# The second layer's attention logits in 64-row tiles, two tiles side by side

### Which function is being tuned?

```python
qkv = (x @ qkv_w.T + qkv_b).reshape(B, T, 3, 16, 16).transpose(2, 0, 3, 1, 4)
q, k, v = qkv[0], qkv[1], qkv[2]                      # 16 heads of 16
logits = jnp.einsum('bhqd,bhkd->bhqk', q, k) / SCALE  # SCALE = 4
dist = jnp.abs(pos[None, :] - pos[:, None])
logits = logits - softplus(decay_alpha)[:, None, None] * dist[None]
attn = jax.nn.softmax(logits, axis=-1)
out = jnp.einsum('bhqk,bhkd->bhqd', attn, v)
out = out.transpose(0, 2, 1, 3).reshape(B, T, D) @ out_w.T + out_b
```

### Which lines change?

A unit is now two heads of one group of four heads: 64 rows of a half, 328 columns, 16 units for a sample. The mask `gmask` repeats after four heads, so `kb` holds 4 copies of a half instead of 8, and its two row groups serve two units, which are issued one after the other at tile positions (0, 0) and (64, 0). The banks are 4, 5 and 2 in turn; queries move to bank 0 and the row sums to bank 3. The ring has eight buffers and turning runs four units behind. The other steps are placed at other units.

```diff
-        UNITS1 = [(half, t, n, min(3, HH - n)) for half in range(KC) for t in range(NT) for n in range(0, HH, 3)]
+        UNITS1 = [(half, t, g, n) for half in range(KC) for t in range(NT) for n in range(0, GH, 2) for g in range(2)]
         NU1 = len(UNITS1)
+        RING = 8
+        LAG = 4
+        LOGITS = [(4, 5, 2)[u % 3] for u in range(NU1 - 1)] + [5]
+        FREED = [u - max([w for w in range(u) if LOGITS[w] == LOGITS[u]] or [w - NU1 for w in range(NU1) if LOGITS[w] == LOGITS[u]]) - 1 for u in range(NU1)]
...
             def logits1(b, p, u):
-                half, t, n, w = UNITS1[u]
+
+                half, t, g, n = UNITS1[u]
+                rows = slice(64 * g, 64 * g + 64)
                 if u == 0:
                     pe.wait_ge(s_q1, 2 * b + 2)
-                if u % (NU1 // 2) == 0:
-                    pe.wait_ge(s_kb, 2 * b + half + 1)
-                since(pe, s_min, NU1 * b + u - 1)
-                mm(bank[4 + u % 2][0:TT, 0:w * T], q1[p][:, half, t * TT:(t + 1) * TT], kb[p][:, half, n:n + w, :],
-                   start=True, stop=True).then_inc(s_sps, 1)
+                    pe.wait_ge(s_kb, b + 1)
+                since(pe, s_min, NU1 * b + u - FREED[u])
+                mm(bank[LOGITS[u]][0:TT, 0:2 * T], q1[p][rows, half, t * TT:(t + 1) * TT], kb[p][rows, half, n:n + 2, :],
+                   start=True, stop=True, tile_position=(64 * g, 0)).then_inc(s_sps, 1)
...
             def step1(b, p, first=False, second=False, final=False):
 
-                for u in range(NU1):
+                for u in range(0, NU1, 2):
+
                     logits1(b, p, u)
+                    logits1(b, p, u + 1)
...
-                    if u >= 2:
-                        turn_probs(b, u - 2)
-                    elif not first:
-                        turn_probs(b - 1, NU1 - 2 + u)
+                    for w in (u - LAG, u + 1 - LAG):
+                        if w >= 0:
+                            turn_probs(b, w)
+                        elif not first:
+                            turn_probs(b - 1, NU1 + w)
...
             def least(b, u):
...
-                since(dve, s_ptps, NU1 * b + u - 3)
+                since(dve, s_ptps, NU1 * b + u - RING + 1)
...
-            for half in range(KC):
-                v.tensor_tensor(kb[0][:, half, :, :], ksb1[:, half:half + 1, :].to_broadcast([P, HH, T]),
-                                hmask[:, :].unsqueeze(2).to_broadcast([P, HH, T]), ALU.mult).then_inc(s_kb, 1)
+            v.tensor_tensor(kb[0], ksb1.unsqueeze(2).to_broadcast([P, KC, GH, T]),
+                            gmask[:, :].unsqueeze(1).unsqueeze(3).to_broadcast([P, KC, GH, T]), ALU.mult).then_inc(s_kb, 1)
```

More of the change, by code:

```diff
@@ L13 @@
 HH = HEADS // KC
+GH = HH // 2
 PC = 6
@@ L75, in early_fusion_kernel @@
         hmask = sb("hmask", [P, HH])
+        gmask = sb("gmask", [P, HH // 2])
         cmask = sb("cmask", [TT, 2, CH], i32)
@@ L220, in early_fusion_kernel @@
         pT = [carve(NT, HH, T) for i in range(2)]
-        ring = [carve(3, T) for i in range(4)]
         q1 = [carve(KC, T) for i in range(2)]
@@ L232, in early_fusion_kernel @@
         ednf = edn[:, :, :].rearrange("p j n -> p (j n)")
-        kb = [ednf[:, i * KC * HH * T:(i + 1) * KC * HH * T].rearrange("p (c h t) -> p c h t", c=KC, h=HH) for i in range(2)]
+        kb = [ednf[:, i * KC * GH * T:(i + 1) * KC * GH * T].rearrange("p (c k t) -> p c k t", c=KC, k=GH) for i in range(2)]
+        ring = [ednf[:, FFC * GN + i * 2 * T:FFC * GN + (i + 1) * 2 * T].rearrange("p (k t) -> p k t", k=2) for i in range(8)]
         hid.append(ednf[:, 0:FFC * GN].rearrange("p (j n) -> p j n", j=FFC))
@@ L361, in _ @@
                 sp.dma_start(rawdown[n], a["edn"][:, n, :, :]).then_inc(s_down, 16)
-            for dst, src in ((arow, "alpha"), (b1c, "b1"), (b2c, "b2")):
+            for dst, src in ((arow, "alpha"), (b1c, "b1"), (b2c, "b2"), (gmask, "gmask")):
                 sp.dma_start(dst[:, :], a[src]).then_inc(s_l1c, 16)
@@ L700, in _ @@
             pe.wait_ge(s_w1in, 64)
-            pe.wait_ge(s_l1c, 16 * 7)
+            pe.wait_ge(s_l1c, 16 * 8)
             def turn1(b):
@@ L721, in queries1 @@
             def queries1(b):
[L722 removed]
+                pe.wait_ge(s_k1, b + 1)
                 for o in range(KC):
@@ L725, in queries1 @@
                         for i, (kw, kx) in enumerate(PRODUCTS):
-                            last = mm(bank[2][:, o * T:(o + 1) * T], wqp[:, c, o * P:(o + 1) * P, kw], xnTp[:, kx, c, :],
+                            last = mm(bank[0][:, o * T:(o + 1) * T], wqp[:, c, o * P:(o + 1) * P, kw], xnTp[:, kx, c, :],
                                       start=(c == 0 and i == 0), stop=(c == KC - 1 and i == 2))
@@ L754, in turn_probs @@
                 for kt in range(NT):
-                    for i in range(w):
-                        last = nc.tensor.transpose(bank[6 + u % 2][0:TT, (kt * w + i) * TT:(kt * w + i + 1) * TT],
-                                                   ring[u % 4][0:TT, i, kt * TT:(kt + 1) * TT], ident[0:TT, 0:TT])
+                    for j in range(2):
+                        last = nc.tensor.transpose(bank[6 + u % 2][0:TT, (kt * 2 + j) * TT:(kt * 2 + j + 1) * TT],
+                                                   ring[u % RING][0:TT, j, kt * TT:(kt + 1) * TT], ident[0:TT, 0:TT])
                 last.then_inc(s_ptps, 1)
@@ L789, in mix1, with sums1 @@
                 last.then_inc(s_pv1, 1)
-            def sums1(b):
+            def sums1(b, final=False):
                 pe.wait_ge(s_rspread, b + 1)
+                pe.wait_ge(s_v1, b + 1 if final else b + 2)
                 for half in range(KC):
                     for t in range(NT):
-                        last = mm(bank[2][:, half * T + t * TT:half * T + (t + 1) * TT],
+                        last = mm(bank[3][:, half * T + t * TT:half * T + (t + 1) * TT],
                                   rspread[0:TT, t, half * P:(half + 1) * P],
@@ L811, in step1 @@
             def step1(b, p, first=False, second=False, final=False):
-                for u in range(NU1):
+                for u in range(0, NU1, 2):
                     logits1(b, p, u)
-                    if first and u == 1:
+                    logits1(b, p, u + 1)
+                    if first and u == 0:
                         shared_down(GR - 1)
                         pe.wait_ge(s_hsh, 2 * GR)
-                    if u >= 2:
-                        turn_probs(b, u - 2)
-                    elif not first:
-                        turn_probs(b - 1, NU1 - 2 + u)
+                    for w in (u - LAG, u + 1 - LAG):
[3 more added lines that the diff above has]
+                            turn_probs(b - 1, NU1 + w)
                     if not (first or second):
@@ L827, in step1 @@
                     if not first:
-                        if u == 3:
+                        if u == 4:
                             mix1(b - 1, 1 - p, 1)
-                        elif u == 5:
+                        elif u == 6:
                             sums1(b - 1)
-                        elif u == 7:
+                        elif u == 8:
                             project_out1(b - 1, 0)
-                        elif u == 8:
+                        elif u == 10:
                             project_out1(b - 1, 1)
@@ L838, in step1 @@
                             turn1(b + 1)
-                        elif u == 6:
+                        elif u == 8:
                             keys1(b + 1)
-                        elif u == 9:
+                        elif u == 12:
                             queries1(b + 1)
-                        elif u == 11:
+                        elif u == 14:
                             values1(b + 1, 0)
                             values1(b + 1, 1)
-                    if u == 10:
+                    if u == 12:
                         if first:
@@ L876, in ff_up @@
                 last.then_inc(s_fups, 1)
-            turn_probs(B - 1, NU1 - 2)
+            turn_probs(B - 1, NU1 - 4)
+            turn_probs(B - 1, NU1 - 3)
             pe.wait_ge(s_min, NU1 * B - 1)
             ff_up(0)
+            turn_probs(B - 1, NU1 - 2)
             turn_probs(B - 1, NU1 - 1)
@@ L884, in _ @@
             mix1(B - 1, 1, 1)
-            sums1(B - 1)
+            sums1(B - 1, final=True)
             router(B - 2)
@@ L1183, in queries1 @@
                 for o in range(KC):
-                    acte(q1[p][:, o, :], bank[2][:, o * T:(o + 1) * T], ACT.Identity, bias=nqb[:, o:o + 1],
+                    acte(q1[p][:, o, :], bank[0][:, o * T:(o + 1) * T], ACT.Identity, bias=nqb[:, o:o + 1],
                          scale=-1.0 / SCALE).then_inc(s_q1, 1)
             def probs(b, p, u):
-                half, t, n, w = UNITS1[u]
+                half, t, g, n = UNITS1[u]
                 if u == 0:
@@ L1192, in probs @@
                 act.wait_ge(s_min, NU1 * b + u + 1)
-                for i in range(w):
```

(76 more changed lines are left out.)

10 lines of the change are left out of this document (5 added, 5 removed).

### What did one profiled run look like?

One profiled execution on the slowest core, in us unless ns is written; L12 is line 12 of the kernel. 1 busy time (PEld: TensorE's weight loads), 2 busy tenths in 40 slices (PEclk: granted clock), 3 DMA queues, 4 the chain that ended last, 5 costly groups with the idle time before them and its releaser, 6 DMA issues.

```text
span 700.7 us, 13648 instructions
## 1 busy us (share of the span) xinstructions
PE 582.4 (83%) x4320; PEld 386.5 (55%) x4321; DVE 411.5 (59%) x1255; ACT 324.1 (46%) x992; POOL 322.3 (46%) x252
## 2 busy tenths in 40 slices
PE   5057889989986356899999978999999799988992
PEld 4044545556543234567777655566666566565771
DVE  0034687567763488445444276677886677748642
ACT  1045434445522134233333126788877578757330
POOL 3005666455440066598233497797679435002000
PEclk9667999899998596999999989999999899999997
DMA  3370000000005601322231100000110000000001
GB/s 125 112 262 25 2 20 19 2 20 19 19 21 193 266 1 30 143 77 82 75 73 39 44 21 20 21 11 22 31 32 11 21 10 0 11 12 10 6 29 44
DMA packets 25262, 34.69 MB, mean 50 GB/s; under 512 B 8614, under 2 KB 20696, under 8 KB 24444
## 3 DMA queue, kind: packets, MB, share of 16 engines
q1 hardware_dynamic: 17148, 21.35, 9.2%
q0 software_dynamic: 7488, 6.43, 4.1%
q10 hardware_dynamic: 576, 6.29, 2.3%
HBM read 24.65 MB, written 6.36 MB: 44 GB/s over the span
## 4 chain that ended last, share of the span: by engine, by line
PE 62%; DVE 15%; issue 6%; ACT 4%; DVEq 0%; ACTq 0%
PE bank L636 8%; PE bank L747 8%; PE bank L471 5%; PE bank L756 4%; PE bank L653 4%; PE bank L907 4%; PE bank L874 3%; PE bank L580 3%; PE bank L590 3%; PE bank L785 2%; ACT eup L1195 2%; PE bank L495 2%; PE bank L806 2%; PE bank L645 2%; DVE eup L1651 1%
## 5 line engine op out<-in xcount | busy, mean ns | idle before, releaser
L1195 ACT ACTIVATE eup<-eup,mn 82x164 f32<-82x164 f32 x256 | 107.7, 423 | 48.1 <-DVE mn L1651 48.1
L747 PE MATMUL bank<-edn,eup 128*82 128x492 f32 (+1 forms) x192 | 88.4, 543 | 4.5 <-DVE mn L1651 3.7
L1651 DVE CUSTOM_DVE_ANT_0 eup<-bank,qb 82x164 f32<-82x164 f32 x256 | 70.7, 320 | 36.3 <-PE bank L747 30.0
L756 PEld LDWEIGHTS bank<-ident,eup 82*82 82x82 f32 x512 | 44.5, 121 | 54.3 <-issue 35.6
L471 PE MATMUL bank<-qb,eup 128*82 128x328 f32 (+1 forms) x192 | 72.7, 487 | 1.2 <-DVE eup L1367 0.7
L1844 POOL TENSOR_TENSOR eup<-eup 128x82 f32<-128x82 f32 (+3 forms) x32 | 19.4, 637 | 97.3 <-DVE eup L1338 97.3
L636 PE MATMUL bank<-eup,tiles 128*128 x336 | 59.2, 326 | 0.8 <-issue 0.8
L1940 POOL DMA_INDIRECT tiles<-routed_out,slot x32 | 45.5, 1422 | 28.3 <-DMA routed_out<-tiles 19.6
L756 PE MATMUL bank<-ident,eup 82*82 82x82 f32 x512 | 53.3, 237 | 5.1 <-ACT eup L1195 3.3
L1195 ACT ACTIVATION_READ_ACCUMULATOR eup<-eup,mn 82x1 f32 x256 | 48.2, 188 | 0.0
L1367 DVE COPY_PREDICATED eup<-cmask,bank 41x328 f32<-41x328 int32 x64 | 33.8, 540 | 24.3 <-PE bank L471 22.1
(11 more groups left out here) (260 smaller groups left out, 1299.2 us busy)
## 6 DMA issues: line engine op xcount, KB each, us to landing
eup<-in_eup ACTq DMA_DIRECT2D x4, 1536.0 KB, 11.4
routed_out<-tiles SPq DMA_DIRECT2D x28, 128.0 KB, 1.7
x2T<-x2Ts SPq DMA_DIRECT2D x16, 164.0 KB, 4.6
eup<-in_w SPq DMA_DIRECT2D x2, 1024.0 KB, 5.7
eup<-in_edn SPq DMA_DIRECT2D x2, 768.0 KB, 9.8
tiles<-in_edn SPq DMA_DIRECT2D x2, 768.0 KB, 13.3
rows_in<-x2s SPq DMA_DIRECT2D x8, 164.0 KB
out<-h SPq DMA_DIRECT2D x8, 164.0 KB
```

The costliest lines, as they stand in the source:

```text
L747: mm(bank[4 + u % 2][0:TT, 0:w * T], q1[p][:, half, t * TT:(t + 1) * TT], kb[p][:, half, n:n + w, :], start=True, stop=True).then_inc(s_sp ...
L756: last = nc.tensor.transpose(bank[6 + u % 2][0:TT, (kt * w + i) * TT:(kt * w + i + 1) * TT], ring[u % 4][0:TT, i, kt * TT:(kt + 1) * TT], ...
L1195: ins = acte(ring[u % 4][0:TT, i, :], ring[u % 4][0:TT, i, :], ACT.Exp, scale=-1.0, bias=mn[:, col:col + 1], accum_out=rsum[p][:, col:col ...
L1651: ins = v.tensor_tensor_reduce(out=ring[u % 4][0:TT, i, :], in0=bank[4 + u % 2][0:TT, i * T:(i + 1) * T], in1=fade[t][:, half * HH + n + i ...
```

### What were the times without the change?

| | before |
|---|---|
| median of 3 runs | 699.44 us (698.15 to 703.47) |
| the profiled execution's own time | 702.86 us |
| span of the profiled execution | 700.7 us |
| PE (TensorE) busy | 582.4 us, 83% |
| DVE (VectorE) busy | 411.5 us, 59% |
| ACT (ScalarE) busy | 324.1 us, 46% |
| POOL (GpSimd) busy | 322.3 us, 46% |
| logits matmuls (L747), PE busy in all | 88.4 us, 192 records |
| the first and the last logits matmul start at | 419.0 and 614.6 us |

### Did it help?

New time over old: 1.098, so slower.

The changed kernel takes 772.97 us (median of 4 runs, 763.55 to 779.2) against 700.88 us (4 runs); the ratio is 1.098, 95% interval 1.087 to 1.110. It is 72 us slower.

A forecast was written before the change was run, and what follows sets the result against it. TensorE bounded the second layer's attention; the limit would move to VectorE and ScalarE. A sample falling from 23.54 to 20.8 us saves 22 us over 8, the mask product 2, a longer drain costs perhaps 2: 677 us, range 664 to 694.

The forecast's parts named there:

- TensorE bounded the attention before: Second layer's attention: TensorE sets the pace, working 24.74 us of a 25 us stretch, 23.3 us of a 23.54 us sample.
- two 64-row tiles run side by side: Second layer's logits: the two tiles of a pair run at once, so a sample pays 5.9 us in place of 11.0.
- the column tiles of the value product: Value product, taken as evidence of overlap: 32 records of 164 columns pass in 1.25 us, about a quarter of the in-a-row price.
- The size of that gain: Second layer's logits on TensorE: 5.1 us less a sample, leaving TensorE 18.2 us.
- the ring of eight and the lag of four leave them room: Second layer's attention: VectorE and ScalarE, each about 19.3 us a sample, become the limit with room; step put at 20.8 us.
- The way to the other side: Second layer's logits: tiles don't overlap or a bank wait splits pairs, 0.9 us dearer a sample, about 705 us; slower 0.06.
- won't vanish: Second layer's attention: waits between three engines remain, so a sample was put at 20.8 us against engines at about 19.3.
- The mask product: First sample, VectorE ahead of the first logits: two products of 2.1 us are halved, saving 2 us.
- the two more copies on each engine: VectorE and ScalarE each copy 8 turned tiles instead of 6, adding 0.3 us a sample.

The follow-up runs named there:

- one shift alone: Changed kernel with the next sample's norm, VectorE's router copy, ScalarE's residual copy and TensorE's output projection moved to other units: 776.28 us, ratio 1.099.
- the other 19 us: Changed kernel with only ScalarE's copy of a turned unit made one unit earlier, four behind instead of five: 754.04 us, ratio 1.071.

### Why was the prediction wrong?

It forecast 677 us, faster, and the kernel takes 773. The main cause is the new fixed order of the work: TensorE waits for results of ScalarE and VectorE that stand at the same unit or one behind it, its idle time in the attention goes from 11.8 to 49.3 us, and the low clock that comes with the gaps makes the rest dearer. Moving those steps, and nothing else, took the kernel from 773 to 722 us, 51 of the 72 us back. Beside it stands a second cost that ate the gain of the overlap: the 64-row tiles, which cost time at each change of form and come with a lower clock.

- That TensorE bounded the attention before was right: 23.4 of 23.5 us busy in a sample, 24.74 of 25.
- That two 64-row tiles run side by side was right, though it was concluded from the column tiles of the value product: a pair's four records pass in 0.78 us, and the next work starts 0.72 us behind the pair's start, where two full-row tiles hold the engine for 1.10 us.
- The size of that gain was wrong. The forecast was 5.1 us a sample, from busy time per tile (1.00 and 0.74 us), which counts the tail that the next matmul overlaps. From start to next start the old tiles cost 0.83 us (492 columns) and 0.55 us (328), so 8 x 0.83 + 4 x 0.55 = 8.8 us a sample; the new pairs cost 8 x (0.72 + 0.10 for the change of form ahead of them) = 6.6 us. The gain is 2.3 us a sample, 18 us in all, before the clock. Busy time times clock over the attention says about the same (an estimate): 16 us less work, against 38 us more that the low clock added.
- The step that failed worst was "the ring of eight and the lag of four leave them room", with 20.8 us put for a sample, VectorE and ScalarE as the limit. A sample took 33.75 us. Ring and lag say how much data may wait between the engines; they don't loosen the order in which each engine works. TensorE's turn of an odd unit needed a copy that ScalarE makes only behind the exponentials of the unit before the pair (24.5 us of waits in 30 places); its output projection, its turn of the next sample and its router needed steps that VectorE or ScalarE do in the same pair of units (9.6, 4.2 and 3.9 us). In the old kernel these stood at least one unit apart, and no such sum was over 3.7 us.
- The granted clock was left out of the forecast altogether. It fell from 0.98 to 0.81 over the attention. Part follows from the gaps: with full rows in place of the tiles and the gaps left in (41.6 us idle) it was 0.92, and with the order mended as well 0.98 again. Part comes with the tiles: with them it was 0.93 in the mended order, and in the old kernel, where only the form of the matmuls was changed and TensorE waited less (5.7 us idle), it stood at 0.50 for 30 and for 35 us while TensorE was busy nearly all the time (30.00 and 34.65 us). That kernel took 747 us against 703. The Trainium skill, TensorE: Matmul & The Clock Gate, Part 1 (The HAM clock gate), says that the clock is set by how busy the engine has recently been. The gaps fit that; the 35 us at 1.2 GHz, through which the trace has the engine busy, do not, and there the measurement decides.
- The way to the other side that the forecast named was tiles that don't overlap, 705 us. They do overlap, and the time is 68 us beyond that: the waits among three engines, named only as "won't vanish", were the way that came true.
- The mask product was right, one of 1.7 us for two of 2.1, and so were the two more copies on each engine.

How much each part costs depends on the other. Taking the tiles out gave 16 us with the waits in place and 7 us (not resolved) once the steps were moved, while tiles issued one at a time cost 44 us in the old order and 64 us in a one-unit version of the new one. With full rows and mended order (715 us) the kernel is still 12 us over the one before. In the attention TensorE is idle 7.5 us longer (19.3 against 11.8) and busy 4.5 us longer at the same clock; whether that comes from VectorE's copies, for which it waits 12.0 us and which were not moved, or from 16 units in place of 12 stays open.

### What carries over to other kernels?

When the order on an in-order engine is changed, go through every wait in it and count how many units lie between the producer's place and the consumer's; a wait for something that is made at the same unit stops that engine and, through it, the producer. Two such chains hide each other, here of the copies and of the other steps: one shift alone brought nothing, the other 19 us, both together 51 us. Price a matmul by the distance to the next start, not by its busy time, and look at the granted clock before taking work or rows away from TensorE.

### What did the runs show of the hardware?

- 64-row tiles of the two row groups run at the same time: 0.72 us for two of 328 float32 columns, 0.71 for one alone, as against 1.10 us for two full-row tiles.
- A change between 64-row tiles and 128-row matmuls costs about 0.21 us there and back, the mean over the twelve of a sample: a single tile of 328 columns holds TensorE for 0.71 us where a full-row one holds it for 0.55, and most of the matmuls ahead of a tile hold it for some 0.1 us more. The Trainium skill, TensorEngine Tiling (Array Packing), Key Properties, says that changing the tiling mode drains the engine; the traces agree with that.
- The granted clock stayed at 1.2 GHz through a 35 us stretch of almost unbroken 64-row and 128-row matmuls, after a pause from which the same kernel with full rows was back at 2.4 GHz within 10 us; a second such stretch took 30 us. At 2.4 GHz the same mix held the full clock for 90 us. What the chip counts there, the runs don't show.
